# A pair of heads in one exponential, one bank for P times V, and the transposed scores first in each step

### What does this kernel compute?

```python
# x: (8, 256, 128), 16 heads of 8 channels; float32 throughout
def _adaln(x, c, norm_w, scale_w, scale_b, shift_w, shift_b): ...   # RMS norm, gain and shift by batch
def _attention(x, attention_mask, qkv_w, proj_w, proj_b):
    ...
    attn = jnp.einsum('bhnd,bhmd->bhnm', q, k) * HEAD_DIM ** (-0.5)
    attn = jnp.where(mask == 0, -jnp.inf, attn)
    ...
    p = jax.nn.softmax(attn, axis=-1)
    out = jnp.einsum('bhnm,bhmd->bhnd', p, v).transpose(0, 2, 1, 3).reshape(B, N, C)
    return out @ proj_w.T + proj_b
def _mlp(x, w1, b1, w2, b2):
    h = x @ w1.T + b1
    x1, x2 = jnp.split(h, 2, axis=-1)
    return jax.nn.silu(x1) * x2 @ w2.T + b2
x = x + _attention(_adaln(x, ...), ...)
x = x + _mlp(_adaln(x, ...), ...)
```

### What does the change do?

Both heads' transposed scores go to two neighbouring banks (3 and 4, or 5 and 6), and one instruction takes the exponentials of both. P times V keeps bank 7 alone, so a batch's first product waits until the batch before has been drained, and its two halves are done together one step late. The maxima's transposes, two squares, and the values of chunks 2 and 3 take places in the ring of three banks that the query scores use, some of which ScalarE reads. The values of chunks 2 and 3 move from steps 5 and 7 to steps 13 and 21. In each step the transposed scores stand ahead of the query scores.

```diff
-PRE_V = (-1, 3, 5, 7)
+PRE_V = (-1, 3)
+LATE_V = (-1, -1, 13, 21)
...
+KEY_BANKS = 3
+PV_BANK = 7
...
         if p < UNITS:
             items += [("scores", p, 0), ("scores", p, 1)]
-        items += [("turn", k) for k in range(RING_TURNS) if turn_position(k) == p]
+        items += [("turn", k) for k in range(HALVES) if turn_position(k) == p]
+        items += [("values", c) for c in range(BC, NC) if LATE_V[c] == p]
         items += [("project", c) for c in range(NC - 1) if project_position(c) == p]
-        items += [("square", c) for c in range(EARLY, NC - 1) if square_position(c) == p]
+        items += [("square", c) for c in range(NC - 1) if square_position(c) == p]
...
+def key_bank(u):
+
+    return KEY_BANKS + u % 2 * 2
...
             def ring_bank(n):
 
                 if n >= RING:
-                    pe.wait_ge(s_ad, drained(n - RING))
+                    before = ITEMS[n - RING]
+                    if not read_by_scalar(before):
+                        pe.wait_ge(s_ad, drained(n - RING))
+                    elif before[0] == "values":
+                        pe.wait_ge(s_v_out, before[1] + 1)
+                    elif before[0] == "turn":
+                        pe.wait_ge(s_turned, before[1] - RING_TURNS + 1)
+                    else:
+                        pe.wait_ge(s_inv2, 2 * before[1] + 1)
                 return bank[:, n % RING, :]
...
             def key_scores(u):
...
-                if v + 1 >= RING:
-                    pe.wait_ge(s_e, v + 1 - RING + 1)
+                if u >= 2:
+                    pe.wait_ge(s_e, u - 1)
...
-                        mm = nc.tensor.matmul(bank[:, RING + (v + r) % RING, t * N:(t + 1) * N],
+                        mm = nc.tensor.matmul(bank[:, key_bank(u) + r, t * N:(t + 1) * N],
...
             def p_times_v(q, t):
...
                     if quad == 0 and b >= 1:
-                        pe.wait_ge(s_turned, 2 * b + 1 - RING_TURNS + 1)
+                        pe.wait_ge(s_od, b)
...
             for p in range(UNITS + LEAD):
                 u = p - LEAD
+                if u >= 0:
+                    key_scores(u)
                 if p < UNITS:
                     query_scores(p)
-                if u >= 0:
-                    key_scores(u)
...
                 if u >= LAG:
-                    p_times_v((u - LAG) // 2, (u - LAG) % 2)
+                    q, t = divmod(u - LAG, 2)
+                    if q % 4 or t:
+                        if t and q % 4 == 0:
+                            p_times_v(q, 0)
+                        p_times_v(q, t)
                 if p % 4 == 0 and 4 <= p <= UNITS:
                     turn_maxima(p // 4 - 1)
...
-                for par in range(2):
-                    v = 2 * u + par
-                    act.wait_ge(s_b, v + 1)
-                    nc.scalar.activation(p_exp[:, u % 4, par, :, :],
-                                         bank[:, RING + v % RING, :].rearrange("p (t q) -> p t q", t=KT),
-                                         ACT.Exp, scale=D ** -0.5).then_inc(s_e, 1)
+                act.wait_ge(s_b, u + 1)
+                nc.scalar.activation(p_exp[:, u % 4, :, :, :],
+                                     bank[:, key_bank(u):key_bank(u) + 2, :].rearrange("p r (t q) -> p r t q", t=KT),
+                                     ACT.Exp, scale=D ** -0.5).then_inc(s_e, 1)
...
-                if u % G == LAG and G < u < G * (B - 1):
+                if u % G == 1 and G < u:
                     drain_output(u // G - 1)
```

More of the change, by code:

```diff
@@ L52 @@
 MEAN_BANKS = [3, 4, 3, 4, 7]
-QK_BANKS = [(5, 6), (7, 4), (5, 6), (5, 6), (7, 6)]
-V_BANKS = [6, 7, 7, 5]
+QK_BANKS = [(5, 6), (7, 4), (5, 6), (5, 6), (5, 7)]
+V_BANKS = [6, 7]
 TINY = float(2 ** -63)
-PRE_Q = (-1, -1, 1, 4, 8)
+PRE_Q = (-1, -1, 1, 4, 7)
 PRE_K = (-1, -1, 2, 6, 8)
-PRE_V = (-1, 3, 5, 7)
+PRE_V = (-1, 3)
+LATE_V = (-1, -1, 13, 21)
 PRE_NORM = (-1, -1, -1, 0, 2)
@@ L110, in ring_items, with read_by_scalar @@
             items += [("scores", p, 0), ("scores", p, 1)]
-        items += [("turn", k) for k in range(RING_TURNS) if turn_position(k) == p]
+        items += [("turn", k) for k in range(HALVES) if turn_position(k) == p]
+        items += [("values", c) for c in range(BC, NC) if LATE_V[c] == p]
         items += [("project", c) for c in range(NC - 1) if project_position(c) == p]
-        items += [("square", c) for c in range(EARLY, NC - 1) if square_position(c) == p]
+        items += [("square", c) for c in range(NC - 1) if square_position(c) == p]
     return items
+def read_by_scalar(what):
+    return what[0] == "values" or what[0] == "turn" and what[1] >= RING_TURNS or what[0] == "square" and what[1] < EARLY
 ITEMS = ring_items()
@@ L146, in drained, with written @@
 def drained(n):
[L148 to L158, removed]
+    return sum(not read_by_scalar(what) for what in ITEMS[:n + 1])
+def written(n):
+    return drained(n)
+def key_bank(u):
+    return KEY_BANKS + u % 2 * 2
 def build(nc, x_t, small, mask, front_w, back_w, out_t):
@@ L362, in stacks_of @@
                     if c >= STACKS:
-                        sp.wait_ge(s_b, 2 * BC * G * (c - STACKS + 1))
+                        sp.wait_ge(s_b, BC * G * (c - STACKS + 1))
                     else:
@@ L495, in _ @@
                 if k >= 2:
-                    pool.wait_ge(*((s_a, item("turn", k - 2) + 1) if k - 2 < RING_TURNS else
+                    pool.wait_ge(*((s_a, written(item("turn", k - 2))) if k - 2 < RING_TURNS else
                                    (s_turn, k - 2 - RING_TURNS + 1)))
@@ L580, in query @@
                 if e == 4:
-                    pe.wait_ge(s_v_out, 3)
+                    pe.wait_ge(s_rest[0], 4)
                 nc.tensor.matmul(bank[:, QK_BANKS[e][0], at], qkv_w[:, 0:C], h[:, c % 2, at],
@@ L590, in key @@
                     pe.wait_ge(s_v_out, 1)
-                if e >= 3:
+                if e == 3:
                     pe.wait_ge(s_rest[1], e)
+                if e == 4:
+                    pe.wait_ge(s_v_out, 2)
                 nc.tensor.matmul(bank[:, QK_BANKS[e][1], at], qkv_w[:, C:2 * C], h[:, c % 2, at],
@@ L601, in values @@
                     pe.wait_ge(s_inv, 9)
[L602 to L605, removed]
+                out = bank[:, V_BANKS[c], :] if c < BC else ring_bank(item("values", c))
                 for t in range(0, CH, C):
-                    mm = nc.tensor.matmul(bank[:, V_BANKS[c], t:t + C], h[:, c % 2, t:t + C],
+                    mm = nc.tensor.matmul(out[:, t:t + C], h[:, c % 2, t:t + C],
                                           qkv_w[:, 2 * C:3 * C], start=True, stop=True)
@@ L642, in turn_maxima @@
             def turn_maxima(k):
[L643 to L653, removed]
+                turned, done = ring_bank(item("turn", k)), s_a if k < RING_TURNS else s_turn
                 pe.wait_ge(s_mp, 2 * (k + 1))
@@ L668, in mean_square_2 @@
             def mean_square_2(c):
[L669 to L673, removed]
+                squares, done = ring_bank(item("square", c)), s_squares if c < EARLY else s_a
                 pe.wait_ge(s_sq2, c + 1)
@@ L681, in zero_outputs @@
                     pe.wait_ge(s_rest[i], NP)
-                for i in range(2):
-                    nc.tensor.matmul(bank[:, 6 + i, :], zero_row[:, :], ones_row[:, :], start=True, stop=True)
+                nc.tensor.matmul(bank[:, PV_BANK, :], zero_row[:, :], ones_row[:, :], start=True, stop=True)
             def key_scores(u):
@@ L687, in key_scores @@
                 c, at = b // BC, (b % BC) * N
-                v = 2 * u
                 if u % 4 == 0:
@@ L694, in key_scores @@
                 if u == 1:
-                    pe.wait_ge(s_v_out, NC)
-                if v + 1 >= RING:
-                    pe.wait_ge(s_e, v + 1 - RING + 1)
+                    pe.wait_ge(s_v_out, 1)
+                    pe.wait_ge(s_rest[0], NP)
+                    pe.wait_ge(s_rest[1], NP - 1)
+                if u >= 2:
+                    pe.wait_ge(s_e, u - 1)
                 for t in range(KT):
@@ L704, in key_scores @@
                                               tile_position=(r * HEAD_ROWS, 0))
-                        if t == KT - 1:
-                            mm.then_inc(s_b, 1)
+                mm.then_inc(s_b, 1)
             def p_times_v(q, t):
@@ L712, in p_times_v @@
                 if t == 0:
-                    pe.wait_ge(s_e, 4 * q + 4)
+                    pe.wait_ge(s_e, 2 * q + 2)
                     if q == 0:
@@ L717, in p_times_v @@
                         pe.wait_ge(s_zeros, b // BC + 1)
+                        pe.wait_ge(s_v_out, b // BC + 1)
                     if quad == 0 and b >= 1:
-                        pe.wait_ge(s_turned, 2 * b + 1 - RING_TURNS + 1)
+                        pe.wait_ge(s_od, b)
                 for j in range(4):
                     first = (4 * quad + j) * V_WINDOW - side * V_AT
```

(56 more changed lines are left out.)

### What did one profiled run look like?

One profiled execution on the slowest core, in us unless ns is written; L12 is line 12 of the kernel. 1 busy time (PEld: TensorE's weight loads), 2 busy tenths in 40 slices (PEclk: granted clock), 3 DMA queues, 4 the chain that ended last, 5 costly groups with the idle time before them and its releaser, 6 DMA issues.

```text
span 171.6 us, 3688 instructions
## 1 busy us (share of the span) xinstructions
PE 150.7 (88%) x1312; PEld 76.3 (44%) x1312; DVE 141.4 (82%) x236; ACT 133.4 (78%) x249; POOL 83.4 (49%) x135
## 2 busy tenths in 40 slices
PE   7878769979979899899979899888789999998992
PEld 7654235523433344333323333332225876785870
DVE  8776997776989999977999887994653999968992
ACT  8489873795879799977999978999779774797640
POOL 8339948246528344554437541226200474536660
PEclk9999995796999999999999999999999999999999
DMA  4867461527302263722022021030120210010103
GB/s 113 188 251 223 131 184 36 155 72 209 102 0 69 65 173 112 209 74 63 0 69 63 6 75 49 8 101 27 63 61 0 83 43 2 0 61 0 61 4 122
DMA packets 15336, 14.28 MB, mean 83 GB/s; under 512 B 2718, under 2 KB 14422, under 8 KB 15318
## 3 DMA queue, kind: packets, MB, share of 16 engines
q1 hardware_dynamic: 13910, 13.12, 25.5%
q0 software_dynamic: 1408, 0.93, 2.1%
HBM read 4.34 MB, written 3.15 MB: 44 GB/s over the span
## 4 chain that ended last, share of the span: by engine, by line
PE 43%; DVE 17%; ACT 15%; issue 12%; POOL 6%; DMA 5%; SPq 0%; DVEq 0%; POOLq 0%; ACTq 0%
PE bank L722 11%; ACT p_exp L1016 11%; PE bank L635 8%; DVE neg_max L1165 7%; POOL gated_lo L538 5%; PE bank L701 5%; DMA q_stack<-max_rows 4%; PE bank L607 2%; PE bank L593 2%; PE bank L666 2%; PE bank L675 2%; PE bank L772 2%; PE bank L582 1%; DVE k_stack L1075 1%; PE bank L773 1%
## 5 line engine op out<-in xcount | busy, mean ns | idle before, releaser
L1165 DVE TENSOR_REDUCE neg_max<-bank 128x2 f32<-128x512 f32 x128 | 81.7, 686 | 10.3 <-PE bank L635 9.7
L1016 ACT ACTIVATE p_exp<-bank 128x512 f32<-128x512 f32 x128 | 69.2, 594 | 11.9 <-PE bank L701 10.9
L722 PE MATMUL bank<-p_exp,v_all 128*25 128x256 f32 x512 | 41.2, 396 | 0.5
L635 PE MATMUL bank<-k_stack,q_stack 62*128 62x256 bf16 x256 | 26.2, 282 | 7.1 <-DVE neg_max L1165 4.7
L538 POOL TENSOR_TENSOR gated_lo<-rs,gated_hi 128x512 fp32r<-128x512 f32 x14 | 18.4, 1312 | 26.4 <-ACT gated_hi L1045 25.0
L701 PE MATMUL bank<-q_stack,k_stack 64*128 64x256 bf16 x256 | 25.4, 273 | 5.4 <-ACT p_exp L1016 4.4
L515 POOL DMA_DIRECT2D q_stack<-max_rows x32 | 17.7, 555 | 20.5 <-ACT max_rows L965 15.7
L635 PEld LDWEIGHTS bank<-k_stack,q_stack 62*128 62x128 bf16 x256 | 8.4, 95 | 33.9 <-DVE neg_max L1165 29.4
L701 PEld LDWEIGHTS bank<-q_stack,k_stack 64*128 64x128 bf16 x256 | 11.3, 96 | 13.8 <-ACT p_exp L1016 7.8
L722 PEld LDWEIGHTS bank<-p_exp,v_all 128*25 128x25 f32 x512 | 9.5, 102 | 15.8 <-issue 8.1
L499 POOL CAST max_parts<-neg_max 128x16 bf16<-128x16 f32 x16 | 3.1, 196 | 26.2 <-DVE neg_max L1165 26.2
(11 more groups left out here) (116 smaller groups left out, 223.3 us busy)
## 6 DMA issues: line engine op xcount, KB each, us to landing
q_stack<-parts SPq DMA_DIRECT2D x18, 128.0 KB
k_stack<-parts SPq DMA_DIRECT2D x18, 128.0 KB
o_rows<-o_sb SPq DMA_DIRECT2D x8, 256.0 KB, 2.1
o_den<-o_rows SPq DMA_DIRECT2D x8, 128.0 KB, 3.2
o_num<-o_rows SPq DMA_DIRECT2D x8, 128.0 KB, 3.1
out_t<-o_num SPq DMA_DIRECT2D x8, 128.0 KB, 1.9
back<-back_w SPq DMA_DIRECT2D x1, 832.0 KB, 9.0
x_sb<-x_t SPq DMA_DIRECT2D x3, 256.0 KB, 7.0
```

Of the source, the lines that this page charges most:

```text
L635: mm = nc.tensor.matmul(scores[r][:, t * N:(t + 1) * N], q_stack[rows, c % STACKS, g, at + t * 128:at + (t + 1) * 128], k_stack[rows, c % ...
L722: mm = nc.tensor.matmul(bank[32 * j:32 * j + V_WINDOW, 6 + b % 2, half * N:(half + 1) * N], v_all[:, b, t, :, :].rearrange("p h w -> p (h ...
L1016: nc.scalar.activation(p_exp[:, u % 4, par, :, :], bank[:, RING + v % RING, :].rearrange("p (t q) -> p t q", t=KT), ACT.Exp, scale=D ** -0 ...
L1165: nc.vector.tensor_reduce(out=neg_max[:, k % 2, :, par, g], in_=bank[:, n % RING, :].rearrange("p (t k) -> p t k", t=KT), axis=AX.X, op=AL ...
```

### How fast was the old version?

| | |
|---|---|
| time, median of 3 runs | 171.61 us (171.08 to 172.08) |
| span of the profiled execution | 171.6 us |
| TensorE matmul busy | 150.7 us (88%) |
| VectorE busy | 141.4 us (82%) |
| ScalarE busy | 133.4 us (78%) |
| GpSimd busy | 83.4 us (49%) |
| chain that ended last | TensorE 43%, VectorE 17%, ScalarE 15%, issue 12% |

### What happened to the run time?

New time over old: 1.0488, so slower.

The changed kernel takes 179.38 us (median of 4 runs, 178.98 to 180.13) against 171.35 us (median of 4 runs), 8.0 us more. The ratio on record, which is not that of these two medians, is 1.0488 with a 95% interval of 1.043 to 1.0546. Forecast were 173.5 us, 1.9 us above the 171.61 us known then; the measured time lies outside the range given.

A forecast was written before the change was run, and what follows sets the result against it. VectorE's maxima were taken to bound the kernel; minus 3.5 (tail, startup), minus 1 (ScalarE), plus 2 (late values), plus 3 (ring), plus 2 (P times V) gave about 2.5 us slower, less overlap: 173.5 us, between 168.5 and 177.5.

The forecast's parts named there:

- VectorE's maxima bound the kernel: Between about 45 and 115 us: 128 reductions keep VectorE busy for 81.7 us, 1.28 us a step.
- Behind each transpose the ring is one bank short and VectorE idles about 0.5 us, thirteen times: Behind each transpose of maxima: next query scores wait for VectorE to finish both heads, 6 us of idling before any discount.
- Half of those 6 us fall where something else already waits: In the gaps behind the transposes: half counted as hidden by other waiting, so plus 3 us in the sum.
- The order of the scores: In each step, transposed scores ahead of query scores: the prediction's sum has no term for it.
- Two value projections leave the startup, 2 us come back: Startup: about 2 us come back; in the loop both return for 1 us each of TensorE time, plus 2 us.
- ScalarE's smoother, single exponentials bring 1 us: ScalarE's exponentials: minus 1 us in the sum; the single longer exponential should save under 0.1 us a step.
- Doubling P times V puts more work ahead of the query scores and costs 2 us: Once a batch, 0.63 us more ahead of the query scores, seven times, about 0.3 us exposed each: 2 us.
- The last eight steps give 1.5 us: Last eight steps, with no maxima left and ScalarE idling behind TensorE: exponentials wait less, an estimated 1.5 us gained.
- some overlap: In the sum of the terms: about 2.5 us slower, less some overlap, for a forecast of 173.5 us.

The follow-up runs named there:

- the kernel with both costs taken out: The changed kernel with no ring place for the maxima's transposes from the third on (copy replaced by a constant) and query scores first: 171.32 us, ratio 1.0003.

### Why was the prediction right in direction and wrong in size?

The main cause of the 8.0 us: the transposes of the maxima were given a place in the three-bank ring that feeds VectorE. Added alone to the kernel before, that place cost 4.7 us (176.01 us); taken alone out of the changed kernel, in a version that leaves out the subtraction of the maxima, it gave back 5.4 us (173.95 us). The rest came back with the order of the scores: with the ring places out and the query scores first as well, the kernel took 171.32 us, the time of the kernel before (171.35 us).

- *VectorE's maxima bound the kernel.* Right. VectorE works 62 us in the stretch from step 17 to the last maxima, before and after, and the gaps opened there made it 6.6 us longer.
- *Behind each transpose the ring is one bank short and VectorE idles about 0.5 us, thirteen times.* Right, and 0.56 us in the trace (thirteen times 0.5 us are 6.5 us, for which the prediction wrote 6). *Half of those 6 us fall where something else already waits.* This is the step that failed: 3 us were booked, 4.7 to 5.4 us were paid, of 7.3 us of gaps. VectorE was 92% busy there before the change (62.33 of 67.80 us), so there was little other waiting for the gaps to hide in; the trace had already shown six reductions in a row through a transpose.
- *The order of the scores.* The prediction put it at nothing and gave no reason; this is the second step that failed. Undoing the order alone gave 2.0 us (177.40 us), nearly all before step 17: the steps from 7 to the start of step 13 take 13.3 us (30.57 to 43.84) instead of 11.0 us (30.85 to 41.89) with the query scores first. Some 1.3 us of that lie at steps 8 and 9, where VectorE idles 0.73 us each; at step 9 the transposed scores wait for a bank and the query scores queue behind them on TensorE. The other 0.95 us lie at step 12 and go with a lower granted clock (below).
- *Two value projections leave the startup, 2 us come back.* In part. The granted clock between 25 and 45 us is nearly alike in the two traces (by five microseconds 0.58, 0.74, 0.94 and 0.72 before, 0.61, 0.71, 0.97 and 0.69 after), and there the changed kernel gets from its first maxima to those of step 12 in 24.9 us (17.12 to 41.99) instead of 26.0 us (17.05 to 43.08), 1.2 us less. By step 17, behind two ring gaps and the first late projection, that is used up (50.5 and 50.2 us). The move alone was not tried. Each of the two late projections leaves a gap of 0.92 us before the next maxima, close to the 1 us booked.
- *ScalarE's smoother, single exponentials bring 1 us.* Wrong: with the exponentials of a pair split in two again the changed kernel took 179.50 us against 179.38 us, the same. The step that failed is to pay for busy time of an engine that waits. The 1.02 us of one long exponential replace 1.08 to 1.09 us of two back to back, so the instruction itself saves about 0.07 us a unit, on an engine with over 15 us of idle time. The Trainium skill (ScalarE: Activation LUTs, What ACT_TABLE_LOAD costs) gives 0.833 ns per element for an activation; the traces agree, with (1020 - 594) / 512 = 0.83 ns.
- *Doubling P times V puts more work ahead of the query scores and costs 2 us.* Too high for the whole run: with that part alone the kernel took 171.86 us, 0.5 us more and within the noise. Its stretch from step 17 to the last maxima was 1.7 us longer (46.84 to 116.35 us, against 67.8 us), but not where the prediction looked for it: VectorE's idle time before the maxima did not grow (4.9 against 5.1 us), but twice it waited 1.6 instead of 0.55 us for the projection that follows the attention. Behind the last maxima 0.7 us came back (53.0 us to the end instead of 53.6 us); where the rest came back is open.
- *The last eight steps give 1.5 us.* About right: from the end of the last maxima to the end of the program it is 52.3 us (124.9 to 177.2) instead of 53.6 us (118.0 to 171.6).

The forecast of slower therefore held, for its main reason, and its 173.5 us were 5.9 us short: about 2 us on the ring, 2.0 to 2.6 us on the order, 1 us on ScalarE and up to 1 us on the startup, less some 1.5 us on P times V. That makes about 5 us; the terms' own sum of 2.5 us had also been cut to 1.9 us for some overlap, and the small rest is not accounted for.

### What carries over to other kernels?

A ring of buffers that feeds the bounding engine is sized by the steps in it, not by bytes: a small item read by another engine takes a whole place, and for one turn the bounding engine loses its read-ahead. Before putting it there, look in the trace whether that engine runs gaplessly through the point; if it does, price the whole hand-over (0.15 + 0.41 us here) times every visit, and do not write off half of it: of 7.3 us here, 4.7 to 5.4 us were paid. The kernel also makes the gap as long as it is: it waits for the banks of both heads before the first product of either, although the first head's bank is free one reduction (0.64 us) earlier. Starting each head as its own bank comes free was not tried. And on an engine that works in order, put the work that feeds the bounding engine ahead of work that may have to wait.

### What was not expected of the hardware?

A transpose that fills 16 partitions and a quarter of a bank's columns cost as much read-ahead as a full bank of scores. The Trainium skill (PSUM — Partial Sum Buffer, PSUM bank collisions raise a hardware error) has the rule to guard PSUM by bank and quadrant and not by address. By that rule a transpose into the first 16 partitions may not be written while scores in the same bank are read over all 128; no run here tried it.

The granted clock of the startup changed from trace to trace. Between 40 and 45 us it was 0.69 on average in the changed kernel (a mixture of the levels 1.2 and 2.4 GHz), after five microseconds in which TensorE was busy for 2.83 us, and 1.00 with the query scores first, after 3.38 us. It was also below full there with the query scores first in the kernel before (0.72, after 3.43 us) and in the kernel with both costs taken out (0.53, after 3.29 us). The wait before the maxima of step 12 went with it: 1.29 us at 0.69 and 1.62 us at 0.53 in the two changed kernels, against 0.34 us at 1.00. So about 0.95 us of the 2.0 us that the order gave back alone go with the clock. Whether the order brought the clock down stays open: in all three traces with the transposed scores in front it was 0.65 to 0.69 there, and with the query scores in front 1.00 in three and lower in two.
